# Attention: Pool's product without its column of ones, and a division that reads the bank of the carried part

## The diff under test

Pool's product writes only the eight rows of k times v of each head, and ScalarE copies k into the ninth, with a semaphore `k_kept`. `add_inter` writes its sum into bank 7 itself, and `invert` and `divide` read it there; so `read_state` waits until the division of the tile before is done, and `reduce_sums` until the addition is. SyncE reports the end of the first stage of a feed-forward block ahead of its wait for the stores of `h`, not behind it.

```diff
                 if layer == 0:
                     for dst, name in ((wg, "wg"), (wu, "wu"), (wd, "wd")):
                         sp.dma_start(dst[:, :], d[name]).then_inc(experts_loaded, 16)
+                end_stage(sp, stage)
                 for p in range(2):
                     sp.wait_ge(h_stored[p], 8 * (off + GROUPS))
-                end_stage(sp, stage)
                 end_stage(sp, stage + 1)
...
                     pe.wait_ge(kv_ready, i + 1)
+                    pe.wait_ge(k_kept, i + 1)
...
                 def read_state(i, u):
                     pe.wait_ge(q_t_ready, i + 1)
                     wait(pe, state_ready, i)
-                    wait(pe, total_done, i)
+                    wait(pe, att_ready, i)
...
+                def keep_k(i, u):
+
+                    act_e.wait_ge(phi_ready, i + 1)
+                    wait(act_e, sums_done, 3 * i - 3)
+                    act_e.activation(kv[:, u % 2, :].rearrange("p (h e d) -> p h e d", h=HEADS, e=HV)[:, :, HD, :],
+                                     phi[:, u % 4, P:2 * P].rearrange("p (h d) -> p h d", h=HEADS), ACT.Copy).then_inc(k_kept, 1)
...
-                staggered(act_e, TILES, CHUNK_TILES, [(15, keep_q_t), (12, elu_parts), (20, keep_att_t), (10, keep_ln_t),
+                staggered(act_e, TILES, CHUNK_TILES, [(15, keep_q_t), (14, keep_k), (12, elu_parts), (20, keep_att_t), (10, keep_ln_t),
...
-                    pool.tensor_tensor(kv[:, u % 2, :].rearrange("p (h e d) -> p h e d", h=HEADS, e=HV),
-                                       k.unsqueeze(2).broadcast_to([P, HEADS, HV, HD]),
-                                       v.unsqueeze(3).broadcast_to([P, HEADS, HV, HD]), ALU.mult).then_inc(kv_ready, 1)
+                    pool.tensor_tensor(kv[:, u % 2, :].rearrange("p (h e d) -> p h e d", h=HEADS, e=HV)[:, :, 0:HD, :],
+                                       k.unsqueeze(2).broadcast_to([P, HEADS, HD, HD]),
+                                       v[:, :, 0:HD].unsqueeze(3).broadcast_to([P, HEADS, HD, HD]), ALU.mult).then_inc(kv_ready, 1)
...
                     wait(dve, kv_ready, i - 3)
+                    wait(dve, k_kept, i - 3)
...
                 def reduce_sums(i, u):
                     dve.wait_ge(halved, i + 1)
-                    wait(dve, att_ready, i - 1)
+                    wait(dve, total_done, i - 1)
...
-                    dve.tensor_tensor(intra[:, u % 2, :], intra[:, u % 2, :], psum[:, 7, 0:HEADS * HV], ALU.add).then_inc(total_done, 1)
+                    dve.tensor_tensor(psum[:, 7, 0:HEADS * HV], psum[:, 7, 0:HEADS * HV], intra[:, u % 2, :], ALU.add).then_inc(total_done, 1)
...
-                    both = intra[:, u % 2, :].rearrange("p (h e) -> p h e", h=HEADS)
+                    both = psum[:, 7, 0:HEADS * HV].rearrange("p (h e) -> p h e", h=HEADS)
                     dve.reciprocal(recip_den[:, u % 2, :], both[:, :, HD]).then_inc(den_done, 1)
...
-                    both = intra[:, u % 2, :].rearrange("p (h e) -> p h e", h=HEADS)
+                    both = psum[:, 7, 0:HEADS * HV].rearrange("p (h e) -> p h e", h=HEADS)
```

More of the change, by code:

```diff
@@ L263, in build @@
             sem("a_turned"), sem("a_ln_t"), sem("qkv_done"), sem("a_shift"), sem("halved"))
-        a_falls = sem("a_falls")
+        a_falls, k_kept = sem("a_falls"), sem("k_kept")
         a_exps, phi_ready, kv_ready, bo_added = sem("a_exps"), sem("phi_ready"), sem("kv_ready"), sem("bo_added")
```

## The program it belongs to

```python
x = x + 0.5 * ffn(layernorm(x))          # 8 experts, top 2
x = x + attention(layernorm(x))
x = x + 0.5 * ffn(layernorm(x))          # same weights

# attention: 16 heads of 8, chunks of 128 tokens, phi(x) = elu(x) + 1
def step(carry, inp):
    S, z = carry
    qi, ki, vi = inp
    scores = where(mask, einsum('bqd,bkd->bqk', qi, ki), 0)
    num = einsum('bqk,bkd->bqd', scores, vi) + einsum('bqd,bde->bqe', qi, S)
    kcum = cumsum(ki, axis=1) + z[:, None, :]
    den = sum(qi * kcum, axis=-1, keepdims=True)
    out = num / den
    return (S + einsum('bkd,bke->bde', ki, vi), z + ki.sum(axis=1)), out
```

## Where the time went without the edit

| what | value |
|---|---|
| measured time, median of 3 | 1506.19 us |
| the profiled execution's own time | 1509.09 us |
| its span | 1507.1 us |
| TensorE busy | 1247.7 us (83%) |
| VectorE busy | 908.9 us (60%) |
| Pool busy | 868.7 us (58%) |
| ScalarE busy | 762.6 us (51%) |

### Profiler output for the unedited kernel

One profiled execution on the slowest core, in us unless ns is written; L12 is line 12 of the kernel. 1 busy time (PEld: TensorE's weight loads), 2 busy tenths in 40 slices (PEclk: granted clock), 3 DMA queues, 4 the chain that ended last, 5 costly groups with the idle time before them and its releaser, 6 DMA issues.

```text
span 1507.1 us, 34377 instructions
## 1 busy us (share of the span) xinstructions
PE 1247.7 (83%) x9065; PEld 1085.9 (72%) x9066; DVE 908.9 (60%) x2565; ACT 762.6 (51%) x2531; POOL 868.7 (58%) x909
## 2 busy tenths in 40 slices
PE   4327999999999937699999996338999999999936
PEld 4327999999999926365555565237999999999925
DVE  4895444444444447499999997894444444444446
ACT  3404555556555546454444434304555555555555
POOL 0005777677667622498888890006777677767522
PEclk8758999999999976699999998758999999999976
DMA  7511111111111153000000001201111111111165
GB/s 185 170 80 31 45 46 44 44 46 46 44 42 48 41 148 88 1 1 1 0 0 0 1 1 43 70 1 38 44 46 44 44 46 44 44 42 48 37 178 168
DMA packets 83278, 78.79 MB, mean 52 GB/s; under 512 B 11424, under 2 KB 72480, under 8 KB 82848
## 3 DMA queue, kind: packets, MB, share of 16 engines
q1 hardware_dynamic: 65824, 42.04, 9.7%
q0 software_dynamic: 17408, 36.24, 8.5%
HBM read 47.28 MB, written 30.97 MB: 52 GB/s over the span
## 4 chain that ended last, share of the span: by engine, by line
PE 25%; issue 13%; DVE 9%; DVEq 4%; POOL 4%; ACT 3%; DMA 1%; POOLq 0%; ACTq 0%; SPq 0%
PE psum L450 7%; PE psum L453 6%; PE psum L461 6%; DVEq L1018 3%; POOL kv L776 2%; PE psum L518 2%; POOL x L783 1%; DVE hot_place L973 1%; ACT squares L651 1%; DVE ln L1071 1%; DVE ln L1027 1%; PE psum L497 1%; DVE wide L1138 1%; POOL wide L789 1%; ACT slot_sq L628 1%
## 5 line engine op out<-in xcount | busy, mean ns | idle before, releaser
L1042 DVE TENSOR_TENSOR act_t<-silu,psum 128x512 f32<-128x512 f32 x272 | 186.7, 686 | 293.5 <-ACT silu L623 293.3
L754 POOL DMA_INDIRECT out_dram<-slot_out,scatter_now x272 | 269.7, 992 | 162.2 <-DVE slot_out L1047 74.5
L747 POOL DMA_INDIRECT slot_h<-h_dram,gather_now x272 | 275.6, 1013 | 86.7 <-issue 70.8
L450 PE MATMUL psum<-slot_ht,ln 128*128 128x128 f32 x2176 | 298.9, 281 | 14.3 <-DVE ln L1027 11.1
L453 PE MATMUL psum<-slot_ht,ln_t 128*128 128x128 f32 x2176 | 289.1, 276 | 0.0
L461 PE MATMUL psum<-w_down,act_t 128*128 x2176 | 287.6, 275 | 1.2 <-DVE act_t L1042 1.2
L450 PEld LDWEIGHTS psum<-slot_ht,ln 128*128 128x128 f32 x2176 | 265.9, 193 | 30.3 <-DVE ln L1027 30.3
L453 PEld LDWEIGHTS psum<-slot_ht,ln_t 128*128 128x128 f32 x2176 | 266.5, 193 | 0.0
L461 PEld LDWEIGHTS psum<-w_down,act_t 128*128 128x128 f32 x2176 | 264.8, 192 | 1.6 <-issue 1.6
L623 ACT ACTIVATE silu<-psum 128x512 f32<-128x512 f32 x272 | 161.8, 595 | 174.7 <-PE psum L453 174.7
L1027 DVE COPY ln<-w_gate 128x512 f32 x272 | 115.1, 424 | 133.1 <-PE psum L453 129.2
(11 more groups left out here) (186 smaller groups left out, 1733.3 us busy)
## 6 DMA issues: line engine op xcount, KB each, us to landing
wide<-out_dram SPq DMA_DIRECT2D x64, 264.0 KB, 3.2
h_dram<-h SPq DMA_DIRECT2D x32, 256.0 KB, 2.2
slot_h<-h_dram,gather_now POOLq DMA_INDIRECT x272, 2.6
out_dram<-slot_out,scatter_now POOLq DMA_INDIRECT x272, 2.3
out_x<-x SPq DMA_DIRECT2D x16, 256.0 KB, 3.1
w_gate<-in_wg SPq DMA_DIRECT2D x1, 2048.0 KB, 8.1
w_up<-in_wu SPq DMA_DIRECT2D x1, 2048.0 KB, 12.5
w_down<-in_wd SPq DMA_DIRECT2D x1, 2048.0 KB, 16.9
```

The source lines that it names most:

```text
L450: pe.matmul(psum[:, 1 + u % 2, c * P:(c + 1) * P], gate_now[:, u % 2, c * P:(c + 1) * P], slot_ht[:, u % 2, :], start=True, stop=True)
L747: pool.indirect_dma_start(out=slot_h[:, u % 4, :], out_offset=None, in_=h_dram[:, :], in_offset=bass.IndirectOffsetOnAxis(ap=gather_now[:, ...
L754: pool.indirect_dma_start(out=out_dram[:, :], out_offset=bass.IndirectOffsetOnAxis(ap=scatter_now[:, u:u + 1], axis=0), in_=slot_out[:, u ...
L1042: dve.tensor_tensor(act_t[:, u % 2, :], silu[:, u % 2, :], psum[:, 3 + u % 2, :], ALU.mult).then_inc(act_done, 1)
```

## A guess before measuring

The prediction took VectorE to set the pace before, at 4.29 us per turn, and TensorE to bind after, at 3.99. Its sum was 1506.2 - 19 + 4 - 1 = 1490 us, range 1480 to 1501.

## Timing with the edit

New time over old: 0.9866, so faster.

The changed kernel takes 1486.37 us, median of four runs (1483.54 to 1487.0), against 1506.49 us of the kernel before in the same comparison: a ratio of 0.9866, 95% interval 0.9854 to 0.9879. Its profiled span is 1485.0 us, 22.1 less than before.

A forecast was written before the change was run, and what follows sets the result against it.

The forecast's parts named there:

- a division held by Pool: Attention's division, 922 ns with both operands in SBUF, waits for Pool's halving; one operand in PSUM makes it about 0.29 us.
- its cap: In attention's steady turn TensorE binds at 3.99 us of work per tile, so a turn falls by 0.30 us at most.
- the wrong count of tiles: In attention's steady stretch, 28 Pool instructions in 40 us at three per tile, taken as 9.33 tiles, 4.29 us per turn.
- The step that failed: Attention's turns fall from 4.29 to 3.99 us, 19 us over 64 tiles, less about 4 us of that gain.
- the turn of every eighth tile: Attention's turn hanging on ScalarE and the statistics; with fill and drain it takes about 4 us off the gain.
- Pool's shorter product: Pool's product in attention falls from 2.188 to 1.94 us, 0.24 us less, its turn to about 3.5 us of work.
- SyncE's report: SyncE's earlier report at a stage's end may give back 1 us.
- The other side: TensorE's state read waits for a division still slow in PSUM, perhaps 0.15 us by 64, giving 1516 us; slower had 0.04.

## Looking back

### Why the prediction came out right in its time, and where its sum was wrong

**The main cause is a division that no longer waits for Pool.** Putting the sums and the division in PSUM, alone, took the kernel from 1507.1 to 1490.4 us, 16.7 of the 20 us measured for the whole change. Before, the division of 128 elements had both operands in SBUF and took 979 ns in the median, up to 1478, ending in the places read within 0.15 us of the end of Pool's running instruction; it took 278 ns when Pool was idle. After, it takes 274 to 292 ns in all 64 tiles, while Pool's halving of 1.41 us runs beside it as before. The prediction said this: a division held by Pool, freed by one operand in PSUM, at about 0.29 us, with VectorE's turn down to 3.66 us. (VectorE is busy 21.72 of 24.00 us in ordinary turns after, from 707 to 731 us, 3.67 per turn.) It was then an inference from one place of the timeline; a kernel with only the reciprocals in PSUM and the strided sums still in SBUF showed it, with 0.28 us per division and 1493.0 us.

The Trainium skill, page "SBUF — State Buffer", section "Who interferes with whom", says that a VectorE instruction with two SBUF inputs contends with a GpSimd instruction that reads SBUF, and one with at most one SBUF input, outside the two-port modes, doesn't. These traces agree: 0.98 us against 0.28.

**TensorE takes over, and the size of its cap was luck.** The prediction let TensorE's work cap the gain, at 3.99 us per tile. The steady turn after is 4.06 us, and with 0.22 us of work added to TensorE it is 4.28: the cap is real, and was set 0.07 too low. But its working doesn't hold. It took 28 Pool instructions in 40 us for 9.33 tiles, though some of them were cut by the stretch's edges. By the starts of Pool's product, eight turns took the 37.00 us from 702.28 to 739.28, a mean of 4.63, one long turn among them; six ordinary turns took the 25.93 us from 709.15 (span; busy us and instructions of TensorE, its weight load, VectorE, ScalarE, Pool; granted clock, DMA):

```profile
702.28:739.28 37.00, 34.29 (x147) 21.08 (x146) 36.61 (x99) 17.79 (x60) 31.98 (x26) 1.00 0.00 0
709.15:735.08 25.93, 25.66 (x111) 15.77 (x110) 25.93 (x74) 11.09 (x42) 24.01 (x19) 1.00 0.00 0
```

TensorE was busy 4.29 us per turn in the first stretch and 4.28 in the second, where VectorE set the pace, and by these figures next to nothing was to be gained. After the change the same work shows as 23.59 busy us in these same 24.00, or 3.99 per turn of 4.06. So TensorE's busy time was no floor before, and the wrong count of tiles hit the right one by chance. The floor could be seen in the kernel before: in its last ten turns, where the division was held for less (0.33 to 0.57 us in these tiles), the usual turn was already 4.06 us.

**The step that failed is where the gain comes from.** The prediction took 0.30 us off each of 64 turns, 19 us, and then took 4 off the gain for the turn of every eighth tile and for fill and drain, as turns that would give nothing. The rows say the reverse. The ordinary turns of the middle had a mean of 149.37/35 = 4.27 us, not 4.29, and fell to 144.14/35 = 4.12, not to 3.99: 0.15 us each, 5.2 us in all. The first twelve turns gave 2.3 us and the last ten 0.6. The six turns at a change of eight tiles, where VectorE also works out the statistics of eight tiles, gave 9.4 us. There VectorE's `shift`, 8 elements per partition with both operands in SBUF, was in five of them caught behind Pool's product, 1.84 or 1.93 us, and the tile's phi came behind it, for which TensorE waited 1.53 us in the turn read. The change doesn't touch that instruction, but with the division done early it starts inside Pool's halving, ends with it, and takes 0.35 us in five of the six turns. That is no cure, only a better moment: in the kernel with the sums and the division in PSUM and nothing else, `shift` took 0.75 or 0.76 us in four of these turns, and 4.08 in the first, behind three Pool instructions in a row, in a turn of 8.39 us. The two errors, too much gain on the ordinary turns and none on the long ones, nearly cancelled. The average over 40 us hid both: such a stretch holds about one of these long turns in nine.

**The clock was left out.** Three of those six turns had the lower level of TensorE's clock behind the wait (a granted clock of 0.50, 0.57 and 0.50 in three microseconds of each) and took 7.6 to 8.1 us, where two with the full clock and a `shift` of 1.84 us took 6.9. After the change the clock is 1.00 from 660 to 860 us. This part of the gain was in no term of the sum.

**Pool's shorter product was rightly given no gain in the steady turn.** It takes 1.96 us instead of 2.17 (1.94 predicted). Alone, with ScalarE's copy, it made the kernel 0.23% slower (ratio 1.0014 to 1.0033): most steady turns stayed at 4.30 us, since the division still ended with the halving, whose length is unchanged. One long turn more had `shift` caught in the product (1.71 us instead of 0.17, and 2.1 us more for the turn), and two more had the low clock (2.2 us together). Beside the other two parts it isn't told from nothing: the changed kernel without the split took 1487.38 us, 0.9882 of the kernel before (0.9865 to 0.9898), against 0.9866 (0.9854 to 0.9879) with it.

**SyncE's report was mis-sized.** It was put at 1 us. Alone it gave 2.9 us (0.9968 to 0.9991): at the end of the first stage of the second feed-forward block VectorE had waited 3.68 us for SyncE's report, which came behind the stores of `h`, and then 0.79.

**The other side didn't come.** TensorE's read of the carried state now waits for the division, and the prediction held this to be the way to 1516 us if the division stayed slow. It didn't: in the turn read, the division ended 1.07 us ahead of the read. Only in the last turns, where TensorE has little else, did the read wait for it, 3.5 us in three tiles; before, it had waited there 2.9 us for the addition.

### What to carry to other kernels

A small VectorE instruction that takes several times its usual length should be laid on the timeline beside Pool's. If it ends with a Pool instruction and has both operands in SBUF, one operand in PSUM is the thing to try; here it brought 0.98 us down to 0.28, while a mere 8 elements per partition were held for up to 4.08 us. Before cutting work from an engine, see what the ordinary turns and the rare long turns wait for, each by itself; a mean over a stretch mixes them, and here about half of attention's gain (9.4 of 19.5 us) lay in six of 63 turns. Take the length of a turn from the starts of one instruction, not from a count in a window. And doubling one small operation on the next engine shows in one run whether it already sets the pace: here 0.22 us more work made the turn 0.22 us longer.

### What was not expected of the hardware

- Work removed from Pool, with its copy given to a half-idle ScalarE, made the kernel slower: 1.0023. The turns at a change of eight tiles came to 46.6 us instead of 42.2, by one more `shift` caught in Pool's product and two more turns at the low clock (0.50 and 0.55 in three microseconds of each).
- One VectorE instruction of 8 elements per partition, with both operands in SBUF, took anything from 0.17 to 4.08 us, by where it fell among Pool's instructions. In the longest case it stayed behind three of them in a row.
- TensorE's wait of some 1.5 us in these turns was in some cases followed by the lower clock and in others not, in one and the same execution (1.00 at 741 to 744 us, 0.61 at 779 to 782), which makes 1.3 us per turn. What decides between them stays open.
